# Per-token LayerNorm scaling with tokens on partitions, and another start of the input chain, in a fused two-layer kernel

### What is the reference?

```python
mod = (_silu(L0_c) @ L0_wmod).reshape(L0_c.shape[0], 6, 1, -1)
h = _layernorm(x) * (1 + ca) + sa
x = x + ga * _L0_attn_ref(h, ...)     # in it:
#   u = silu(conv(h @ W_in.T)); d_in, Bm, Cm = split(u @ W_x.T)
#   delta = softplus(d_in @ W_dt.T + b_dt)
#   state = state * exp(delta * A) + delta * Bm * u ;  y_t = sum(state * c_t)
#   out = ((y + u * D) * silu(z)) @ W_out.T + residual ;  layernorm(out) * ln_g + ln_b
x = x + gb * _L0_ffn_ref(_layernorm(x) * (1 + cb) + sb, ...)
x = x + ga * _L1_attn_ref(_layernorm(x) * (1 + ca) + sa, ...)   # in it a layernorm of h @ W_in.T
x = x + gb * _L1_ffn_ref(_layernorm(x) * (1 + cb) + sb, ...)
```

### What was edited?

- LayerNorms: the centring matmul now takes the tokens as its stationary side, 128 at a time, so its result has tokens on partitions. ScalarE squares each piece of 128 tokens and sums it in the same instruction. GpSimd adds epsilon and takes the root, VectorE multiplies each token by its root straight from PSUM, and TensorE transposes the result; the modulation reads that from PSUM. In the first LayerNorm behind the scan VectorE also does the addition that GpSimd did.
- The start: the taps are loaded as one row of 1024 values (4 KB), spread over the partitions by TensorE, and multiplied with the projection by VectorE; before they came spread already, as part of W1 (512 KB), and GpSimd multiplied. The ten columns of modulation that aren't needed for the first LayerNorm stand behind the first convolution. The rows of B for the first four ticks come from TensorE (b_first), copied by ScalarE; b_sb has six buffers in place of four. TensorE gets matmuls without use in its early waits (warm).
- The order tables are new throughout, and some small preparations moved.

The diff, cut to its core:

```diff
-W1_PARTS = [("w_in", 2 * DI), ("conv_row", TAPS * DI)]
+W1_PARTS = [("w_in", 2 * DI)]
...
-SPREADS = 4
+SPREADS = 6
...
+FIRST = 4
+STATES = 512 // CHUNKS[0][1]
+WARM = 6
...
+    ("E", "in_centre", (-3.5, 1.929, 9.5)), ("S", "in_square", (-3.938, 1.5, 21.5)),
+    ("G", "in_root", (-9.5, 1.5, 16.5)), ("V", "in_scale", (-0.917, 6.5, 23.5)),
+    ("S", "in_scale", (None, None, None)), ("E", "in_spread", (-1.667, 7.5, 20.75)),
+    ("S", "in_mod", (-3.875, 11.5, 24.5)), ("E", ("conv_a", 0), (1.071, 13.5, 29.5)),
...
+    ("G", "du", (None, 38.667, 86.5)), ("E", "dtx", (-1.333, None, None)), ("V", "dtx", (-0.833, None, None)),
+    ("E", "outw", (1.571, None, None)), ("V", "outw", (-0.417, None, None)),
+    ("E", ("b_first", 0), (1.786, None, None)), ("S", ("b_first", 0), (-3.188, None, None)),
+    ("E", ("b_first", 1), (1.857, None, None)), ("S", ("b_first", 1), (-3.062, None, None)),
+    ("E", "modulation", (1.714, None, None)), ("V", "modulation", (-0.083, None, None)),
...
+                sp.dma_start(x_in[:, n:L], x[:, n:L]).then_inc(ld["x1"], 16)
                 sp.dma_start(wm[:, 2 * P:], wmod[:, 2 * P:]).then_inc(ld["wmod1"], 16)
-                sp.dma_start(x_in[:, n:L], x[:, n:L]).then_inc(ld["x1"], 16)
                 sp.dma_start(W3[:], w3s).then_inc(ld["w3"], 16)
-                for k in range(NS * NC):
+                for k in range(FIRST, NS * NC):
...
+                def warm(n):
+
+                    for _ in range(n):
+                        nc.tensor.matmul(da[1][:, 0:P], ones[:], ones[:], start=True, stop=True)
+
+                def prepare_conv():
+
+                    pe.wait_ge(ld["rows"], 16)
+                    for d in range(ND):
+                        nc.tensor.matmul(conv_p[d][:], ones[0:1, :], conv_row[:, d * TAPS * P:(d + 1) * TAPS * P],
+                                         start=True, stop=True).then_inc(s["rows_p"], 1)
+
...
-                def variance(name, squares, T):
+                def centred(name, pairs, T):
 
                     o = take(pe, name)
...
-                        last = nc.tensor.matmul(o[:, j:j + 1], squares[:, j * P:(j + 1) * P], mean, start=True, stop=True)
+                        for k, (x_of, rows) in enumerate(pairs):
+                            last = nc.tensor.matmul(o[:, j * P:(j + 1) * P], x_of[:, j * P:(j + 1) * P], rows,
+                                                    start=(k == 0), stop=(k == len(pairs) - 1))
...
-                def spread(name, roots, T):
+                def turned(name, tokens, T):
...
                     for j in range(T // P):
-                        last = nc.tensor.transpose(o[:, j * P:(j + 1) * P], roots[:, j:j + 1].to_broadcast([P, P]), ident)
...
+                    elif kind == "b_first":
+                        pe.wait_ge(s["bc_f"], 1)
+                        o = take(pe, name)
+                        for k in range(STATES):
+                            row = i * STATES + k
+                            last = nc.tensor.matmul(o[:, k * T:(k + 1) * T], ident[0:NS, row:row + 1].to_broadcast([NS, P]),
+                                                    bc_f[0:NS, t0:t0 + T], start=True, stop=True)
+                        filled(last, name)
...
-                        several(name, [(w_outc[:, k, :], own(yg, r)[:, k]) for k in range(ND)]
-                                + [(centre, h_at(t0, T))], T)
-                    elif kind == "var":
-                        pe.wait_ge(sr["r_sq"], of(r, "r_sq", i + 1))
-                        variance(name, own(sq, r), T)
...
-                        one(name, centre, own(xr, r), T)
+                        centred(name, [(own(xr, r), centre)], T)
...
+                pe.wait_ge(s["ones"], 1)
+                warm(WARM)
+                prepare_conv()
+                warm(2)
...
-                    if (phase, c, st) == ("before", 0, "in_var"):
-                        prepare_dt(0)
-                    if (phase, c, st) == ("before", 0, "in_spread"):
-                        prepare_dt(1)
-                    if (phase, c, st) == ("before", 0, "bc"):
-                        prepare_out()
+                    if (phase, c, st) in (("before", 0, "in_centre"), ("before", 0, "in_spread")):
+                        warm(WARM)
...
+                def squares(o, spare, sums_of, first, nt, done):
+
+                    for j in range(nt):
+                        ins = nc.scalar.activation(spare[:, j * P:(j + 1) * P], o[:, j * P:(j + 1) * P], ACT.Square,
+                                                   scale=P ** -0.5, accum_out=sums_of[:, first + j:first + j + 1])
+                    ins.then_inc(done, 1)
...
+                        nc.scalar.activation(b_sb[:, a:a + STATES, 0:T],
+                                             o[:, 0:STATES * T].rearrange("p (k t) -> p k t", k=STATES),
+                                             ACT.Copy).then_inc(s["b_first"], 1)
...
-                        nc.scalar.activation(own(sq, r), o[:, 0:T], ACT.Square).then_inc(sr["r_sq"], 1)
-                        nc.scalar.activation(own(xc, r), o[:, 0:T], ACT.Copy).then_inc(sr["r_xc"], 1)
+                        squares(o, own(sq, r), var, tiles.start, T // P, sr["r_var"])
...
-                        nc.scalar.activation(own(hc, r), own(xn, r), ACT.Identity, bias=vcol(shift),
+                        o = full(act, (r, ("spread", i)))
+                        nc.scalar.activation(own(hc, r), o[:, 0:T], ACT.Identity, bias=vcol(shift),
                                              scale=vcol(scale)).then_inc(sr["hc"], 1)
...
-                    pool.wait_ge(ld["w1"], 16)
-                    for d in range(ND):
-                        rows = w1("conv_row").rearrange("p (k c) -> p k c", k=TAPS)[:, :, d * P:(d + 1) * P]
-                        nc.gpsimd.tensor_tensor(w_conv[:, :, d * P:(d + 1) * P], rows, w1("w_in", P, d * P)[:, None, :]
-                                                .to_broadcast([P, TAPS, P]), ALU.mult).then_inc(s["w_conv"], 1)
...
-                    pool.wait_ge(s[f"b_spread{k % SPREADS}"], 16 * (k // SPREADS + 1))
+                    if k < FIRST:
+                        pool.wait_ge(s["b_first"], k // STATES + 1)
+                    else:
+                        pool.wait_ge(s[f"b_spread{k % SPREADS}"], 16 * ((k - FIRST) // SPREADS + 1))
...
+                        nc.gpsimd.tensor_scalar(var[:, tiles], var[:, tiles], EPS, None, ALU.add).then_inc(sr["r_eps"], 1)
+                        pool.wait_ge(sr["r_eps"], of(r, "r_eps", i + 1))
                         nc.gpsimd.tensor_tensor(rstd[:, tiles], var[:, tiles], minus_half[:, tiles],
                                                 ALU.pow).then_inc(sr["r_rstd"], 1)
...
-                    elif st == ("norm", 0):
-                        pool.wait_ge(sr["r_xn"], of(r, "r_xn", 1))
-                        pool.wait_ge(s["lift"], r + 1)
-                        nc.gpsimd.tensor_tensor(own(xr, r), own(xn, r), own(x_in, r), ALU.add).then_inc(sr["x_upd"], 1)
...
+                def prepare_conv(d):
+
+                    dve.wait_ge(s["rows_p"], d + 1)
+                    dve.wait_ge(ld["w1"], 16)
+                    nc.vector.tensor_tensor(w_conv[:, :, d * P:(d + 1) * P],
+                                            conv_p[d][:].rearrange("p (k c) -> p k c", k=TAPS),
+                                            w1("w_in", P, d * P)[:, None, :].to_broadcast([P, TAPS, P]),
+                                            ALU.mult).then_inc(s["w_conv"], 1)
...
+                def scaled(o, tokens, roots, nt, done):
+
+                    nc.vector.tensor_tensor(tokens.rearrange("p (j f) -> p j f", f=P),
+                                            o[:, 0:nt * P].rearrange("p (j f) -> p j f", f=P),
+                                            roots[:, :, None].to_broadcast([P, nt, P]), ALU.mult).then_inc(done, 1)
...
-                    elif kind == "eps":
-                        o = full(dve, (r, ("var", i)))
-                        nc.vector.tensor_scalar(var[:, tiles], o[:, 0:nt], EPS, None, ALU.add).then_inc(sr["r_var"], 1)
...
+                    elif kind == "scale":
+                        o = full(dve, (r, ("centre", i)))
+                        dve.wait_ge(sr["r_rstd"], of(r, "r_rstd", i + 1))
+                        scaled(o, own(xc, r), rstd[:, tiles], nt, sr["r_xc"])
...
-                        dve.wait_ge(sr["r_xc"], of(r, "r_xc", 1))
-                        nc.vector.scalar_tensor_tensor(out=own(xn, r), in0=own(xc, r), scalar=vcol(G_LN),
-                                                       in1=o[:, 0:T], op0=ALU.mult, op1=ALU.mult).then_inc(
-                            sr["r_xn"], 1)
-                    elif kind == "norm":
-                        o = full(dve, (r, ("spread", i)))
-                        dve.wait_ge(sr["r_xc"], of(r, "r_xc", i + 1))
-                        nc.vector.tensor_tensor(own(xn, r), own(xc, r), o[:, 0:T], ALU.mult).then_inc(sr["r_xn"], 1)
```

(117 more changed lines are left out.)

86 lines of the change are left out of this document (50 added, 36 removed), and 144 rows, old and new, of tables (BEFORE, BEHIND).

### Where does the old version spend its time?

How to read it: one execution, slowest core, us unless ns; L and a number is a source line. 1 busy time by engine, 2 the same in 40 slices (tenths; PEclk the granted TensorE clock), 3 DMA queues, 4 the chain that set the end, 5 groups by cost and what they waited for, 6 DMA issues and landing times.

```text
span 291.0 us, 3938 instructions; the slowest of 8 cores (283.8 to 291.0 us)
## 1 busy us (share of the span) xinstructions
PE 239.6 (82%) x1160; PEld 185.1 (64%) x1160; DVE 189.1 (65%) x394; ACT 181.0 (62%) x340; POOL 116.7 (40%) x126
## 2 busy tenths in 40 slices
PE   2599668875369878799888879999999999866995
PEld 1497435444258655578657758888887888644664
DVE  1030567589998999749997886868313305388573
ACT  4004745998946886968966696976655453545260
POOL 1401067778999229388463840800010001231100
PEclk9999988997558999799988999999999999988699
DMA  7993155755233101201214200000000000000001
GB/s 157 303 326 128 19 92 67 77 53 138 72 92 98 65 3 61 69 18 52 54 28 43 53 12 19 2 0 2 1 0 0 20 0 0 3 0 0 1 19 37
DMA packets 8900, 15.87 MB, mean 55 GB/s; under 512 B 1152, under 2 KB 6176, under 8 KB 8752
## 3 DMA queue, kind: packets, MB, share of 16 engines
q1 hardware_dynamic: 8592, 15.46, 23.3%
q10 hardware_dynamic: 288, 0.17, 0.2%
HBM read 15.03 MB, written 0.59 MB: 54 GB/s over the span
## 4 chain that ended last, share of the span: by engine, by line
PE 45%; DVE 14%; POOL 13%; DMA 9%; issue 8%; ACT 8%; SPq 1%; POOLq 0%; DVEq 0%; ACTq 0%
PE bank L598 15%; POOL state L925 9%; PE bank L593 7%; PE da L598 5%; DMA b_sb<-b_rows 5%; DVE state L1032 4%; DMA W<-in_w 3%; PE y L565 3%; DVE prod L1045 2%; PE da L593 2%; PE bank L640 2%; ACT da L763 1%; PE bank L527 1%; PE c_all L578 1%; PE c_all L535 1%
## 5 line engine op out<-in xcount | busy, mean ns | idle before, releaser
L925 POOL TENSOR_TENSOR state<-du,b_sb 128x512 f32<-128x512 f32 (+1 forms) x48 | 78.0, 1630 | 17.1 <-DMA b_sb<-b_rows 11.7
L1032 DVE TENSOR_TENSOR_SCAN state<-da,carry,state 128x512 f32<-128x512 f32 (+1 forms) x64 | 62.6, 1005 | 2.9 <-ACT da L763 2.2
L763 ACT ACTIVATE da<-delta,neg_a 128x256 f32<-128x256 f32 (+1 forms) x96 | 51.3, 545 | 19.2 <-DVE state L1032 18.1
L1045 DVE TENSOR_TENSOR prod<-state,c_all 128x512 f32<-128x512 f32 (+1 forms) x48 | 40.6, 846 | 10.3 <-issue 6.6
L950 POOL TENSOR_TENSOR rstd<-var,minus_half 128x2 f32<-128x2 f32 x20 | 14.5, 725 | 76.2 <-DVE var L1114 76.1
L565 PE MATMUL y<-C,prod 128*128 128x128 f32 x256 | 39.4, 291 | 0.0
L598 PE MATMUL bank<-h,W 128*128 128x256 f32 x144 | 35.5, 396 | 1.8 <-ACT h L858 1.2
L565 PEld LDWEIGHTS y<-C,prod 128*128 128x128 f32 x256 | 33.3, 152 | 3.3 <-issue 0.7
L578 PE MATMUL c_all<-bc,sel_c 96*128 96x256 bf16 (+1 forms) x48 | 15.7, 327 | 20.3 <-DVE prod L1045 15.3
L598 PEld LDWEIGHTS bank<-h,W 128*128 128x128 f32 x144 | 27.5, 199 | 6.6 <-ACT h L858 1.4
L1032 DVE TENSOR_TENSOR_SCAN state<-da,state 128x256 f32<-128x256 f32 x32 | 20.4, 676 | 7.0 <-ACT da L763 4.2
(11 more groups left out here) (225 smaller groups left out, 409.5 us busy)
## 6 DMA issues: line engine op xcount, KB each, us to landing
b_sb<-b_rows SPq DMA_DIRECT2D x32, 128.0 KB, 4.6
b_sb<-b_rows SPq DMA_DIRECT2D x16, 256.0 KB, 3.2
W<-in_w SPq DMA_DIRECT2D x1, 3524.0 KB, 22.0
W<-in_w SPq DMA_DIRECT2D x1, 768.0 KB, 7.7
W<-in_w SPq DMA_DIRECT2D x1, 736.0 KB, 9.7
h<-in_wmod SPq DMA_DIRECT2D x1, 640.0 KB, 11.5
out<-x_in SPq DMA_DIRECT2D x4, 128.0 KB, 1.9
x_in<-in_x SPq DMA_DIRECT2D x1, 384.0 KB, 12.4
```

The costliest lines, as they stand in the source:

```text
L763: nc.scalar.activation(da[d][:, 0:T], delta[:, d, t0:t0 + T], ACT.Exp, scale=neg_a[:, d * NS + n:d * NS + n + 1]).then_inc(s["da"], 1)
L925: nc.gpsimd.tensor_tensor(state[:, k % RING, :, 0:T], du[:, :, t0:t0 + T], b_sb[:, k % SPREADS, None, 0:T].to_broadcast([P, ND, T]), ALU.m ...
L1032: nc.vector.tensor_tensor_scan(tile, da[d][:, 0:T], tile, carry[:, n, d:d + 1] if c else 0.0, ALU.mult, ALU.add).then_inc(s["state"], 1)
L1045: nc.vector.tensor_tensor(prod[:, k % PRODS, :, 0:T], state[:, k % RING, :, 0:T], c_all[:, None, 0:T].to_broadcast([P, ND, T]), ALU.mult). ...
```

### What were the times without the change?

| what | value |
|---|---|
| time, median of 3 runs | 292.58 us (292.53 to 293.31) |
| the profiled execution's own time | 292.81 us |
| its span, slowest core | 291.0 us (cores 283.8 to 291.0) |
| PE busy | 239.6 us, 82% of the span |
| DVE busy | 189.1 us, 65% |
| ACT busy | 181.0 us, 62% |
| POOL busy | 116.7 us, 40% |
| first weight load (W1), 768 KB | 7.7 us from issue to landing |
| second weight load (W2), 736 KB | 9.7 us |
| third weight load (W3), 3524 KB | 22.0 us |
| POOL roots behind the scan, 20 of them | 14.5 us |

### What was expected?

Three bounds in turn: a head where nothing can scan, a scan paced mainly by VectorE, a tail with TensorE nearly always busy. 292.6 - 10.5 + 1.5 - 4.5 - 2 = 277.1 us; predicted 277 us, range 269 to 285.

### Faster or slower?

Change in run time: -5.9%.

The changed kernel takes 275.56 us (median of 4 runs, 273.79 to 276.01) against 292.55 us (4 runs): a ratio of 0.9414, 95% interval 0.9337 to 0.9491, or 17.0 us less. The profiled executions span 274.2 us after and 291.0 us before, on core 7 both times. Some executions, whatever the kernel, show a lower granted clock on the cores of a die and take some per cent longer, and the times given for the experiments are medians of the others.

A forecast was written before the change was run, and what follows sets the result against it.

The forecast's parts named there:

- an earlier start: Head, before the scan: first convolution at about 11.5 us, first state product near 27 us, 10.5 us earlier than before.
- work moved into the scan: Chunk 1's centring and its squares then land in the scan, giving 1.5 us back.
- TensorE time behind the scan: Tail, TensorE nearly always busy: each 256-token LayerNorm loses 0.50 us of variance matmuls; about eleven LayerNorms, 4.5 us saved.
- shorter chains at the end: Very end: variance and epsilon hops go, squares split, GpSimd gains an epsilon; perhaps 0.4 us for each of five, 2 us.
- less 2 and 1.4: Behind the first convolution: some 2 us of chunk 1's centring and 1.4 us of waiting for B go.
- plus 4.3 for the modulation: Head: the twenty modulation matmuls, with w_dtx 4.26 us before the convolution, now stand ahead of B's rows.
- The strongest way to be slower: Scan: moved chunk 1 work and split squares stretch each of 48 ticks by 0.3 us, 296 us; chance of slower 0.04.

### Why was the prediction right, and where it was not?

The forecast of 277 us (269 to 285) holds the measured 275.56 us, and the direction was right. Its sum was -10.5 for an earlier start, +1.5 for work moved into the scan, -4.5 for TensorE time behind the scan and -2 for shorter chains at the end. Between the same pieces of work the two traces differ by -7.4 us at the start, +1.5 in chunk 0, -6.6 in chunk 1, -8.3 in chunk 2 and +4.0 behind the scan; the last two belong together and give -4.3. So the start brought 3.1 us less than forecast and the end 2.2 us less, and chunk 1 brought 6.6 us for which the sum had no term. That the total is met to 1.5 us is luck, as these misses cancel.

**What made the kernel faster.** No part does it alone. With the new start alone the kernel took 292.9 us, with the new LayerNorm alone 302.5 us, with both in the old order 299.8 us, and only with the order rewritten for them 275.6 us, against 292.6 before. Inside the new order the start and the LayerNorm's freed TensorE time carry the gain: with the start of before put back the kernel took 288.2 us, 12.6 us more, and with the 14.3 us of variance matmuls run again, in columns nobody reads, 285.7 us, 10.1 us more. The two add up to more than the 17.0 us, so they overlap and can't be read as shares. The main cause is this fit of three things: an early start, about 14 us less TensorE work in the LayerNorms, and an order in which the new steps and the long products seldom make VectorE wait in the scan. Each was put back at least in part, and the kernel lost 10 us or more each time (28.2 us with the rests in the old order). Which moves of the order count is not shown.

**The early start: mis-sized.** The forecast put the first convolution at 11.5 us and the first state product 10.5 us earlier, at 27. It was 16.0 us and 8.7 us, and 7.4 us at the first product with C. The missed part is TensorE's own order: it spreads the taps (3.78 us) and runs warm matmuls before it centres the first tokens at 8.56 us, which before began at 5.17 us, and then warm matmuls and the w_dtx product stand ahead of the convolution, whose tokens are ready 2.3 us before it starts. Part of the early start comes from the LayerNorm, for which the sum had no term there: with the start alone the first state product came at 38.4 us, with the new LayerNorm beside it at 32.4 us, and with the order too at 28.9 us. The forecast's own terms also don't add up: 17.6 us from the convolution to the state product before, less 2 and 1.4, plus 4.3 for the modulation, give 30.0 us for the state product and not 27, 7.6 us earlier and not 10.5. It took 12.9 us from the convolution to the state product, less than the 15.5 or 18.5 us that these two sums allow; the twenty modulation matmuls took 2.3 us there and not 4.3.

**1.5 us given back in chunk 0: met in size, not shown for its reason.** The forecast gave it to chunk 1's centring and squares, which now fall in the scan. From the first product of chunk 0 to that of chunk 1 the time went from 41.45 to 42.96 us. But that stretch also took in chunk 2's convolution (TensorE has 11.54 us of convolutions there, and had 4.30), and 1.3 us more had been lost just ahead of it, from the first state product to the first product with C: 5.21 us in place of 3.88, at a granted clock of 0.50 in place of 1.00.

**TensorE time behind the scan, -4.5 us: the mechanism was right, the place too narrow.** The variance matmuls were 14.2 us of TensorE in the trace before and are gone, and centring in pieces of 128 tokens costs what it did (21.9 us before, 22.4 after, all its groups summed). Behind the scan they were 6.45 us, for eleven LayerNorms; eleven at the forecast's 0.50 us would be 5.5, and its 4.5 was put lower without a reason. The stretch behind the scan grew all the same, from 86.9 to 90.9 us, since about 8 us of the long products of the feed-forward and expert layers moved into it. Taken with chunk 2, where TensorE is busy about as densely, it is 4.3 us shorter, and TensorE is busy 4.3 us less (127.05 and 122.79 us). With the variance matmuls run again these two stretches were 5.3 us longer; the other 4.5 of the 9.8 us of span lay ahead of them, where the forecast counted nothing.

**2 us from shorter chains at the end: not borne out.** The 4.3 us above are TensorE's own and leave nothing for it. In the one pair of LayerNorms compared, the time from the start of the centring to the end of the modulation was 4.34 us before (250.66 to 255.00) and 4.16 us after, 0.2 us less and not 0.4. The variance and one hop are gone; two squares with a read of the sum after each, and GpSimd's epsilon, came. These are the rows after:

```profile
254.19 0.71 PE L634 MATMUL bank<-C,x_in 128*128 128x128 f32 x4
...
254.94 0.28 ACT L806 ACTIVATE xn<-bank 128x128 f32<-128x128 f32 x1 [0.25 <-PE bank L634]
255.11 0.19 ACT L806 ACTIVATION_READ_ACCUMULATOR xn<-bank 128x1 f32 x1
...
255.65 0.22 POOL L1016 TENSOR_SCALAR var<-var 128x2 f32<-128x2 f32 x1 [6.93 <-ACT xn L806]
```

**The step that failed: the order table was taken as given.** The prediction had no term for chunk 1 of the scan, and it gave 6.6 us. VectorE is busy 59.90 of 67.76 us there before and 58.54 of 61.13 us after, so 5.3 of the 6.6 us are idle time of VectorE that went. Its products with C had waited 5.1 us in all, 4.0 of them behind a hidden layer of 8.86 us in one piece on TensorE; in the new order a spread of C stands within that layer, and such a wait is gone. With the old order for the rests alone the changed kernel took 303.8 us. The wait behind that layer was back (4.1 us), a scaling waited 4.2 us for its root and a gate layer 4.3 us, and chunk 1 was 14.0 us longer and chunk 2 16.7 us. With the new LayerNorm alone, in the old order, the products waited 7.9 us in chunk 2, where it had been 1.4 us, once behind 3.9 us in which TensorE waited for a scaling that held its bank. So places that keep VectorE supplied are what the order gives, and the new LayerNorm needs new ones. The split of that one layer was not tried by itself. A run that moved the second rest's hidden layers out of chunk 2, behind the scan, took 309.4 us and left the piece in chunk 1 where it was, so it doesn't bear on it. What the order would bring the old LayerNorm stays open too, as the one run of that (314.1 us) stalled on places that I had chosen.

**The strongest way to be slower** was split squares and moved work crowding the fixed orders. In the new order it didn't happen: ScalarE is busy 5.3 us less. In the old order the kernel was slower, 302.5 us with the new LayerNorm alone, but by late spreads of C, late roots and a held bank in chunk 2 and not by a longer tick throughout.

### What carries over to other kernels?

- In a kernel whose engines take hand-placed steps in fixed orders, a cheaper step is only cheaper after its consumers and producers are placed again. Test a part alone and you may measure the misfit, here 10 us with the new LayerNorm alone, in place of the part.
- Cut two traces at the same pieces of work (here the products with C) before explaining a total: a right sum can hide 3.1 us missing at the start and 6.6 us gained where nothing was forecast. Where work moves from one stretch to the next, read the two together: 8.3 us gained in chunk 2 and 4.0 us lost behind it were one gain of 4.3 us.
- Time put into a tuned order can cost more than the same time taken out of another gains: 14 us of matmuls in the LayerNorms cost 10.1 us when put into the kernel after and gave 3.5 us when taken out of the kernel before. An experiment that only adds a cost gives no share of a gain.
- Look in the trace of an experiment for the piece that it was to move. Here one run moved another rest's layers, and the wait that it was to remove was still there.

### What was not expected of the hardware?

The granted clock after fell to half right behind a stretch in which TensorE had no idle time, in spite of 40 warm matmuls (8.4 us in all), matmuls without use, placed before. In the kernel before it stayed at 1.00 up to 37.6 us, with TensorE busy 6.59 of its first 15.40 us. Stretches of the kernel after (length; busy us and count of PE, PEld, DVE, ACT, POOL; granted clock, DMA share, GB/s):

```profile
20.00:26.00 6.00, 6.00 (x41) 4.84 (x39) 2.96 (x10) 4.88 (x11) 0.00 (x0) 1.00 0.49 172
26.00:30.00 4.00, 4.00 (x11) 2.77 (x12) 2.28 (x15) 1.54 (x4) 1.11 (x1) 0.54 0.22 42
30.00:34.10 4.10, 2.19 (x9) 1.63 (x9) 3.09 (x6) 3.46 (x14) 4.10 (x5) 0.50 0.17 40
```

That is 1.2 of the 2.4 GHz for the matmuls that make B's first rows (3.66 us for 8), just where the first state product waits for them. In the 6 us before the fall TensorE did, among others, 20 matmuls of a single column and products with 32 stationary columns. What the warm matmuls bring or cost wasn't tried by itself; the run with the start of before has none, and its granted clock up to the first product was 0.98.

A square with its sum takes ScalarE two instructions: 0.27 to 0.28 us for 128 columns and 0.19 to 0.22 us to read the sum, overlapping in part; a pair for 256 tokens ends about 0.6 us after its start, where the plain square and copy of 256 columns ended 0.66 us after theirs (250.55 to 251.21 before).
